# Inverse square roots of the local layers: one power on GpSimd in place of a Newton iteration on VectorE

## The edit

The nine Newton instructions and the seed on DVE go, for both roots. DVE still brings the norms (`norms_in`) and the variance (`ln_var`) out of PSUM. GpSimd then raises them to the power -0.5 in one `tensor_tensor`, against a tile that holds -0.5 in every place. In the order of DVE `outputs` now stands ahead of `split_key_scales`. In the order of GpSimd the variance stands after `key_tail`, and the norms after `tokens`.

```diff
 memsets:
+                       (exponent[:, :], -0.5), ...
 GpSimd:
+            def inverse_norms(u):
+                after(pool, norm_in, u.n)
+                after(pool, exp_ready, u.n - 2, 2, 2)
+                own_wait(pool, passed)
+                nc.gpsimd.tensor_tensor(rnorm[u.odd][:, :], norm[:, :], exponent[:, :], ALU.pow).then_inc(rnorm_ready, 1)
+            def inverse_deviations(u):
+                after(pool, var_in, u.n)
+                after(pool, lnspread_ps, u.n - 1)
+                own_wait(pool, passed)
+                nc.gpsimd.tensor_tensor(rstd[:, :], var[:, :], exponent[:, 0:1], ALU.pow).then_inc(rstd_ready, 1)
             def step(at):
                 key_tail(at(2))
+                inverse_deviations(at(6))
                 halves_across(KEYS, at(1))
                 tokens(at(0))
+                inverse_norms(at(2))
                 halves_across(QUERIES, at(1))
 VectorE:
             def norms_in(u):
                 after(dve, nT_ps, u.n)
+                after(dve, rnorm_ready, u.n - 1)
                 nc.vector.tensor_scalar(norm[:, :]...,
-                                        1e-24, None, ALU.max).then_inc(norm_read, 1)
-                dve.wait_ge(norm_read, count(u.n))
+                                        1e-24, None, ALU.max).then_inc(norm_in, 1)
-            def newton(u):
-                after(dve, exp_ready, u.n - 2, 2, 2)
-                nlink.start(NEWTON * u.n)
-                newton_rsqrt(nc, nlink, rnorm[u.odd][:, :], norm[:, :], ntmp[:, :], rnorm_ready)
-                dve.wait_ge(rnorm_ready, count(u.n))
             def split_key_scales(u):
+                after(dve, rnorm_ready, u.n)
                 after(dve, parts_ps, u.n - 1)
-            def ln_rstd(u):
+            def ln_var(u):
                 after(dve, var_ps, u.n)
-                after(dve, lnspread_ps, u.n - 1)
-                vlink.start((1 + NEWTON) * u.n)
-                vlink(nc.vector.tensor_scalar(var[:, :], line_bank[:, UNIT:UNIT + 1], EPS, None, ALU.add))
-                newton_rsqrt(nc, vlink, rstd[:, :], var[:, :], vtmp[:, :], rstd_ready)
+                after(dve, rstd_ready, u.n - 1)
+                nc.vector.tensor_scalar(var[:, :], line_bank[:, UNIT:UNIT + 1], EPS, None, ALU.add).then_inc(var_in, 1)
             def step(at):
...
                 norms_in(at(2))
-                newton(at(2))
+                outputs(at(4))
                 split_key_scales(at(2))
-                outputs(at(4))
                 residual(at(5))
```

More of the change, by code:

```diff
@@ L652, in local_layers @@
         nT = sb("nT", [P, UNIT])
-        norm, ntmp, rnorm = sb("norm", [P, 2 * HEADS]), sb("ntmp", [P, 2 * HEADS]), two("rnorm", [P, 2 * HEADS])
+        norm, exponent, rnorm = sb("norm", [P, 2 * HEADS]), sb("exponent", [P, 2 * HEADS]), two("rnorm", [P, 2 * HEADS])
         key_rest, key_parts, key_partsT = sb("key_rest", [P, HEADS]), sb("key_parts", [P, PARTS], BF16), sb("key_partsT", [PARTS, UNIT], BF16)
@@ L661, in local_layers @@
         xc, lsq, xn, h = (sb(s, [P, UNIT]) for s in ("xc", "lsq", "xn", "h"))
-        var, rstd, vtmp = (sb(s, [P, 1]) for s in ("var", "rstd", "vtmp"))
+        var, rstd = (sb(s, [P, 1]) for s in ("var", "rstd"))
         gelu, act_out = sb("gelu", [P, NFB, UNIT]), sb("act_out", [P, NFB, UNIT])
@@ L678, in local_layers @@
         swap_ready = [ctx.enter_context(nc.semaphore(f"loc_swap_ready{i}")) for i in range(2)]
-        norm_ps, nT_ready, nT_ps, norm_read, rnorm_ready = sem("norm_ps"), sem("nT_ready"), sem("nT_ps"), sem("norm_read"), sem("rnorm_ready")
+        norm_ps, nT_ready, nT_ps, rnorm_ready = sem("norm_ps"), sem("nT_ready"), sem("nT_ps"), sem("rnorm_ready")
         parts_ready, parts_ps, partsT_ready, spread_ps = sem("parts_ready"), sem("parts_ps"), sem("partsT_ready"), sem("spread_ps")
@@ L688, in local_layers @@
         ff_ps, gelu_ready, hidden_ready, y_ps, xa_done = sem("ff_ps"), sem("gelu_ready"), sem("hidden_ready"), sem("y_ps"), sem("xa_done")
-        links, nlinks, plinks, vlinks = sem("links"), sem("nlinks"), sem("plinks"), sem("vlinks")
+        links, plinks = sem("links"), sem("plinks")
+        norm_in, var_in = sem("norm_in"), sem("var_in")
         passed, x_ready = sem("passed"), sem("x_ready")
@@ L696, in local_layers @@
         SWAP, VMOVE = 16 * 2, 16 * 6
-        NEWTON = 9
-        MEMSETS = 6
+        MEMSETS = 7
         KEYS, QUERIES = 0, 1
@@ L746, in _ @@
             memsets = ((kr[1][:, :, UNIT:UNIT + WIN], 0.0), (vodd[1][:, 1, :], 0.0), (key_parts[:, :], 0.0),
-                       (xa[0:DH, SEQ:SEQ + 2], 0.0), (xa[DH:P, 0:1], 0.0), (xbu[0][DH:P, 0:1], 0.0))
+                       (exponent[:, :], -0.5), (xa[0:DH, SEQ:SEQ + 2], 0.0), (xa[DH:P, 0:1], 0.0), (xbu[0][DH:P, 0:1], 0.0))
             assert len(memsets) == MEMSETS
@@ L788, in key_tail @@
                 nc.gpsimd.tensor_tensor(kr[u.odd][:, :, 0:WIN], kr[1 - u.odd][:, :, UNIT:UNIT + WIN], kept, ALU.mult).then_inc(ktail, 1)
+            def inverse_norms(u):
+                if u is None:
+                    return
+                after(pool, norm_in, u.n)
[3 more added lines that the diff above has]
+            def inverse_deviations(u):
+                if u is None:
+                    return
+                after(pool, var_in, u.n)
+                after(pool, lnspread_ps, u.n - 1)
+                own_wait(pool, passed)
+                nc.gpsimd.tensor_tensor(rstd[:, :], var[:, :], exponent[:, 0:1], ALU.pow).then_inc(rstd_ready, 1)
             def step(at):
                 key_tail(at(2))
+                inverse_deviations(at(6))
                 halves_across(KEYS, at(1))
                 tokens(at(0))
+                inverse_norms(at(2))
                 halves_across(QUERIES, at(1))
@@ L1144, in _ @@
             dve.wait_ge(mask_ready, START + 1)
-            nlink, plink, vlink = Links(dve, nlinks), Links(dve, plinks), Links(dve, vlinks)
+            plink = Links(dve, plinks)
             def rotate_cos(i, u):
@@ L1173, in norms_in @@
                 after(dve, nT_ps, u.n)
+                after(dve, rnorm_ready, u.n - 1)
                 nc.vector.tensor_scalar(norm[:, :].rearrange("t (s c y) -> t c s y", s=4, c=4),
                                         norm_bank[:, UNIT:2 * UNIT].rearrange("t (c s y) -> t c s y", c=4, y=2)[:, :, 0:4, :],
-                                        1e-24, None, ALU.max).then_inc(norm_read, 1)
-                dve.wait_ge(norm_read, count(u.n))
-            def newton(u):
-                if u is None:
-                    return
-                after(dve, exp_ready, u.n - 2, 2, 2)
-                nlink.start(NEWTON * u.n)
-                newton_rsqrt(nc, nlink, rnorm[u.odd][:, :], norm[:, :], ntmp[:, :], rnorm_ready)
-                dve.wait_ge(rnorm_ready, count(u.n))
+                                        1e-24, None, ALU.max).then_inc(norm_in, 1)
             def split_key_scales(u):
@@ L1308, in step @@
                 gated(at(7))
-                ln_rstd(at(6))
+                ln_var(at(6))
                 reciprocals(at(4))
```

## The computation

```python
def l2norm(t):
    return t / jnp.maximum(jnp.linalg.norm(t, axis=-1, keepdims=True), 1e-12)
...
def attn_layer(x, Wqkv, qs, ksc, Wo):
    ...
    q = l2norm(q) * qs
    k = l2norm(k) * ksc
    ...                                   # rotation of q and k
    out = local_attention(q, k, v)        # windows of 32, softmax
    return out.transpose(0, 2, 1, 3).reshape(b, n, INNER) @ Wo

def ffn_layer(x, g, bln, W1, b1, W2, b2):
    mu = x.mean(-1, keepdims=True)
    var = ((x - mu) ** 2).mean(-1, keepdims=True)
    xn = (x - mu) / jnp.sqrt(var + 1e-05) * g + bln
    hg = xn @ W1 + b1
    a, gate = jnp.split(hg, 2, -1)
    return a * jax.nn.gelu(gate, approximate=False) @ W2 + b2
for i in range(DEPTH):                    # DEPTH = 6
    x = attn_layer(shift_tokens(x), ...) + x
    x = ffn_layer(shift_tokens(x), ...) + x
```

## Baseline

| | |
|---|---|
| time, median of 3 runs | 1219.38 us (1213.35 to 1231.08) |
| the profiled execution, span of its slowest core | 1207.2 us |
| span of the 8 cores | 1191.4 to 1207.2 us |
| busy PE / DVE / ACT / POOL | 84% / 75% / 66% / 19% |
| mean granted TensorE clock, both dies | 0.940 and 0.942 |

### One profiled run, no edit

One profiled execution on the slowest core, in us unless ns is written; L12 is line 12 of the kernel. 1 busy time (PEld: TensorE's weight loads), 2 busy tenths in 40 slices (PEclk: granted clock), 3 DMA queues, 4 the chain that ended last, 5 costly groups with the idle time before them and its releaser, 6 DMA issues. The chain is left out here.

```text
span 1207.2 us, 46820 instructions; the slowest of 8 cores (1191.4 to 1207.2 us)
## 1 busy us (share of the span) xinstructions
PE 1009.1 (84%) x19392; PEld 800.1 (66%) x19392; DVE 901.3 (75%) x2597; ACT 793.1 (66%) x2242; POOL 232.7 (19%) x319
## 2 busy tenths in 40 slices
PE   6876698789898889889898889888989898876637
PEld 4654577677777777767776777777777777666412
DVE  2855678788888788878888788878888788864563
ACT  2842657586868677777877687868787778781212
POOL 0003222222222212212212222222222222200022
PEclk9987999999999999999999999999999999996655
DMA  7213443434345434336343464343464343410000
GB/s 241 80 30 74 89 91 75 87 72 90 74 89 145 85 75 88 76 72 175 76 87 74 88 160 89 73 89 71 86 162 90 63 87 77 86 35 1 1 0 9
DMA packets 37732, 100.03 MB, mean 83 GB/s; under 512 B 9904, under 2 KB 11056, under 8 KB 37392
## 3 DMA queue, kind: packets, MB, share of 16 engines
q0 software_dynamic: 15360, 50.34, 22.8%
q1 hardware_dynamic: 22160, 46.68, 14.7%
HBM read 21.23 MB, written 0.26 MB: 18 GB/s over the span
## 5 line engine op out<-in xcount | busy, mean ns | idle before, releaser
L1063 ACT ACTIVATE loc_probs<-loc_scored,loc_ebias,loc_rnorm 128x64 f32<-128x64 f32 x768 | 300.2, 429 | 6.8 <-DVE loc_ebias L1217 6.2
L810 PE MATMUL loc_projected<-loc_hs,loc_wqk 128*128 128x128 f32 x1536 | 197.5, 283 | 48.0 <-ACT loc_sq L1037 44.7
L810 PEld LDWEIGHTS loc_projected<-loc_hs,loc_wqk 128*128 128x128 f32 x1536 | 183.9, 196 | 59.0 <-ACT loc_sq L1037 53.8
L1063 ACT ACTIVATION_READ_ACCUMULATOR loc_probs<-loc_scored,loc_ebias,loc_rnorm 128x1 f32 x768 | 176.4, 230 | 0.0
L777 POOL DMA_DIRECT2D loc_ks<-loc_msin x96 | 83.2, 1000 | 464.4 <-DVE loc_msin L1167 452.5
L1089 ACT ACTIVATE loc_oT<-loc_projected 128x1024 f32<-128x1024 f32 x48 | 49.2, 1025 | 150.8 <-PE loc_projected L911 150.8
L777 POOL DMA_DIRECT2D loc_qr<-loc_msin x96 | 82.9, 1011 | 292.3 <-DVE loc_msin L1167 292.3
L1167 DVE SCALAR_TENSOR_TENSOR loc_msin<-loc_projected,loc_params,loc_tab 128x1024 f32<-128x1024 f32 x96 | 122.4, 1275 | 0.0
L877 PE MATMUL loc_mixed<-loc_wv,loc_hs 128*64 128x512 f32 x384 | 93.2, 606 | 27.8 <-DVE loc_o L1233 27.8
L1037 ACT ACTIVATE loc_sq<-loc_projected 128x1024 f32<-128x1024 f32 x96 | 100.7, 1049 | 18.4 <-DVE loc_msin L1167 14.6
L1158 DVE SCALAR_TENSOR_TENSOR loc_ks<-loc_projected,loc_params,loc_tab 128x1024 f32<-128x1024 f32 x48 | 61.6, 1284 | 62.1 <-PE loc_projected L810 62.1
(11 more groups left out here) (276 smaller groups left out, 2020.1 us busy)
## 6 DMA issues: line engine op xcount, KB each, us to landing
loc_ks<-loc_msin POOLq DMA_DIRECT2D x96, 256.0 KB, 4.1
loc_qr<-loc_msin POOLq DMA_DIRECT2D x96, 256.0 KB
loc_veven<-loc_vodd SPq DMA_DIRECT2D x192, 64.0 KB, 2.7
loc_veven<-loc_vodd SPq DMA_DIRECT2D x96, 128.0 KB, 4.4
loc_wqk<-wqk_dram SPq DMA_DIRECT2D x12, 512.0 KB, 7.9
loc_wv<-wv_dram SPq DMA_DIRECT2D x6, 512.0 KB, 8.3
loc_wo<-wo_dram SPq DMA_DIRECT2D x6, 512.0 KB, 9.1
loc_tab<-tables_dram SPq DMA_DIRECT2D x1, 2048.0 KB, 10.9
```

The lines of the kernel that those rows point to most:

```text
L810: ins = nc.tensor.matmul(projected[:, p // 4, (p % 4) * UNIT:(p % 4 + 1) * UNIT], wqk[u.layer % 2][:, 1 - i, p * P:(p + 1) * P], hs[u.n % ...
L1063: ins = nc.scalar.activation(probs[u.odd][:, p, hp, :], scored[:, hp, p * 2 * WIN:(p + 1) * 2 * WIN], ACT.Exp, bias=ebias[u.odd][:, k:k + ...
```

## Timing with the edit

Change in run time: +21.5%.

| | before | after |
|---|---|---|
| time, median | 1222.16 us | 1480.26 us |
| ratio, 95% interval | | 1.2154 (1.2059 to 1.2249) |
| span of the profiled slowest core | 1207.2 us | 1471.2 us |
| busy DVE / POOL / PE | 75% / 19% / 84% | 50% / 36% / 73% |
| mean granted TensorE clock, both dies | 0.940, 0.942 | 0.866, 0.867 |

The kernel became 21.5% slower by the ratio; the medians differ by 258.1 us, or 258.1 / 48 = 5.38 us for each unit. DVE did lose its work (901.3 to 733.8 us busy), but a step now takes 25.4 us where it took 20.0.

What follows compares the result with a forecast made beforehand. Handovers between PE, DVE and ACT, no engine alone, set the local layers' pace. Variances 0.3 plus norms 0 to 0.3, less some delay: about 0.35 us a unit, times 48 is 17 us, 1219 to 1202 us; range 1172 to 1245 us.

Steps and rivals of the forecast that it cites:

- the strongest way to a loss: Norms' power takes 2.5 us: key scales and values matmuls about 1.7 us late, near 1286 us; slower by over 2%: 0.19.
- The size of the power: GpSimd's power over the 128x32 norms: estimated at 1 to 1.5 us, the nearest row being a 128x1 product of 806 ns.
- The hidden time: Norms' power behind GpSimd's token copy: up to about 0.8 us is hidden before ACT needs the split; each tenth above is lost.
- The gain from the variances: Transpose of rstd on PE: one power ready about a microsecond earlier, PE had waited 0.28 us; gain 0.3 us a unit.
- Moving the outputs ahead of the key split: Attention outputs on DVE: values matmuls start up to 0.6 us earlier; mostly given back by the power, 0 to 0.3 us a unit.

## Looking back

### Why the prediction was wrong

The forecast was 1202 us, a small gain, with 1286 us as the strongest way to a loss; 1480.26 us was measured. The main cause is the power over the 32 columns of norms on GpSimd, which takes 5.96 us and stands on the path of every unit. With a cheap product of the same shape in the same place the kernel took 1177.05 us, 0.9736 of the kernel before; with the power it took 1.2154 of it.

- The size of the power is the step that failed. It was put at 1 to 1.5 us from a 128x1 product that took 806 ns on GpSimd, as though the price were mostly per instruction; even the strongest rival put it at 2.5 us only. The trace of after shows 0.57 us for one column and 5.96 us for 32, which is 0.16 to 0.17 us a further column, 60 to 70 times an addition's 2.5 ns. With the power cut into 16 key columns first and 16 query columns after, each took 3.42 us in the mean and the time fell to 1298.79 us, which bears out a price per column. The product's row told nothing of the power, and a row of one column could not show a slope.
- The hidden time was well read. The forecast said that a power of up to about 0.8 us behind the token copy stays hidden, as ScalarE uses the split key scales (the key parts) only later, and that anything above is lost (its own rows give 0.88 us). With the cheap product, 0.75 us in the mean, TensorE waited for the key parts 3.4 us in all in 600 us. The power ended 5.42 us after the token copy in the step shown (712.86 - 707.44), which by that rule loses 4.6 us a unit. ScalarE's new wait for the key parts was 4.47 us.
- A term was missing: TensorE's clock. In the 4.9 us in which it had no work the granted clock was 1.00, but the values matmuls behind it ran at 0.54 and took 3.61 us where they had taken 1.94. With matmuls of constants put into the wait, and the power unchanged at 5.96 us, they took their old time and the kernel 1388.96 us: a ratio of 1.1494 in place of 1.2154, so some 1.66 us a unit were the clock's.
- The gain from the variances was put at 0.3 us a unit, from TensorE's own wait for rstd, their inverse root. With only the variances on GpSimd the kernel took 1181.87 us, ratio 0.9774, a gain of 0.57 us a unit. The direction was right and the term about half its true size. ScalarE's wait for the transposes that stand behind rstd, 0.56 us a unit, went nearly whole, and would have been the better row to read it from.
- Moving the outputs ahead of the key split, and taking the Newton steps of the norms off VectorE, was given 0 to 0.3 us a unit. The cheap product, which has all of that and the variances' gain too, is at 0.9736, and the variances alone at 0.9774: 0.0038 x 1210.54 / 48 = 0.1 us a unit, with intervals that overlap, so it may be nothing. The values matmuls did stop waiting for the outputs, as forecast, and ScalarE's wait for them fell from 0.59 to 0.11 us a unit between the two; but its wait for the transposed outputs, later in the step, rose from 3.08 to 3.62 us. What one wait gave, the next took back.
- The slope of the power was the one unknown on which the sign hung, and no row bounded it from above. The range ended at 1245 us all the same, below the forecast's own rival of 1286 us, and a loss of over 2% was given a chance of 0.19.

### What to carry to other kernels

Before moving a chain of cheap instructions to one instruction on another engine, measure that one instruction at the width in use: here the power cost 60 to 70 times an addition per column, and its width, not the count of instructions, set the price. Ask how long the result may be late before an in-order engine stops for it, and add to the stop what it does to TensorE's clock for the work behind. If only part of the result is urgent, compute that part first; it took the loss from 21.5% to 7.3%, but not to a gain. One column was cheap enough to gain 2.3%, 32 were not.

### What the runs showed of the hardware

- GpSimd's power on f32 grows evenly with its columns. The shortest records are 0.54 us for 128x1, 2.90 us for 128x16 and 5.44 us for 128x32: 0.157 us a column up to 16, 0.159 from there to 32. No run tries another function, exponent or engine for the power, so it stays open whether the time hangs on these.
- The price of a pause of TensorE is not the same each time. In the kernel with the key columns first, three steps had a pause of 2.39 us ahead of the key parts. In two of them the values matmuls took 1.94 us and the two groups behind them 0.62 and 1.08 us. In the third they took 2.49, 1.03 and 1.68 us, 1.56 us more in all, at a granted clock of 0.75 and then 0.56. A pause of 1.96 us was followed by 2.48 us of values matmuls, one of 2.67 us by 1.94 us, and one of 3.34 us by 3.35 us, at a granted clock of 0.56. The length of this pause alone does not tell what it costs.
- The 128x128 square of the centred values on VectorE has no fixed time. Its group in the kernel before, in after, and with the cheap product:

```profile
L1255 DVE TENSOR_TENSOR loc_lsq<-loc_xc 128x128 f32<-128x128 f32 x48 | 29.1, 606 | 1.6
```

```profile
L1268 DVE TENSOR_TENSOR loc_lsq<-loc_xc 128x128 f32<-128x128 f32 x48 | 14.4, 300 | 1.6
```

```profile
L1268 DVE TENSOR_TENSOR loc_lsq<-loc_xc 128x128 f32<-128x128 f32 x48 | 46.6, 970 | 1.7
```

It took 0.29 us where it began after GpSimd's 128x256 product of the same step had ended (721.01 us against 719.39 + 1.24 us in after). Where the two overlapped it took longer, but not always the same: 0.59 us in the kernel before, with the product already running (604.14 us, the product from 603.97 to 605.22 us), and 1.13 us with the cheap product, where the product began behind it (711.40 us, the product from 711.78 us on). The Trainium skill, "GPSIMD Engine Reference", Key points, says that GpSimd shares its SBUF interfaces with VectorE, and that VectorE instructions with two SBUF inputs contend; these rows agree, but no run here isolates it. On the power they say nothing: VectorE's outputs ended at 706.82 us in the step shown of after, as the power's record began, and VectorE stood still behind them.
